# Scan layer: the output product in 128x128 pieces over all eight channel groups, copied by ScalarE, without half sums and without an addition on VectorE

## The chip, the cores and the metric

One Trainium2 chip, of which the kernel uses one core. The metric is the device time of one execution in microseconds; the kernel before took 5372.08 us (median of 3 runs, 5368.58 to 5372.79). The engines are called as in the profile: PE is TensorE, PEld its weight loads, DVE VectorE, ACT ScalarE, POOL GpSimd, SP SyncE, which issues the DMAs.

## The reference

Four layers follow each other on an input x of 8 sequences, 512 tokens, 512 features, all in fp32: two linear-attention layers, one softmax-attention layer and a selective state-space layer. Only the last one is touched. For each sequence b it computes, with E = 1024 channels and N = 16 states per channel:

```python
mz = x_ssm @ Wz.T + bz ; act_mx = silu(x_ssm @ Wx.T + bx)
z1 = mz @ Wc1.T + bc1 ; z1 = _ssm(z1, ...)                 # forward in time
z2 = flip(mz @ Wc2.T + bc2) ; z2 = flip(_ssm(z2, ...))     # backward in time
# _ssm: h = exp(delta * A) * h + delta * B * u ; y = sum_n h * C ; + u * Dp
out = (act_mx * z1 + act_mx * z2) @ Wf.T + bf + skip       # the output product
return x + gate * out
```

The output product multiplies, for each sequence, a 512x1024 array by a 1024x512 one.

## The kernel before

The kernel runs a prologue, three attention layers and a front part of the last layer (all before about 2630 us), and then `scan_layer` (line 2076), which takes the other half of the time. The front part leaves `x + gate * (bf + skip)` in `resid_d` and silu(mx) in `mx_d`.

`scan_layer` goes through 128 **slots**: 8 sequences (b), 2 directions (s), 8 groups of 128 channels (m), so 16 slots for a sequence; `where(slot)` gives (b, s, m). The program calls b a batch, and so does this text; slots are counted from 0 to 15 in a batch. A slot has 8 **chunks** (c) of two states each, and four **quads** of two chunks. All engines run through the slots in orders written out by hand and meet through semaphores only.

- **DVE** does the recurrences: 16 scans of 128x512 a slot (`scan`, L2607), reading the input from the PSUM pair `dbu[chunk % 2]` and the factors from `decay`. Between them stand `step_size` (L2553, in chunk 1), `scaled_input` (L2564, and L2569 when the next slot is of direction 1, in chunk 2), and the two additions of the sums of the slot before, `add_sums` and `add_others` (L2578, L2585, in chunk 4). In every odd slot from batch 1 on, between chunks 6 and 7, stands `output` (L2594).
- **PE** goes through iterations c. In iteration c it first computes the inputs of chunk c + 1 (`inputs`, L2450; it waits until DVE has scanned chunk c - 1, since there are two buffers), and then what stands in this iteration: half of `sums` (L2466) for c = 0 and 2, a whole one for c = 3 and 7, `z_product` of the next slot (L2423) for c = 1, `turn` (four transposes, L2430) and `output` (L2478) for c = 4, `dt_product` (L2405) for c = 5, and halves of `sums` for c = 5 and 6. `sums` waits for `weighted`.
- **POOL** multiplies each scanned quad by C (L2282, `weighted`), builds one eighth of the next direction's diagonals after quad 3 (L2249), multiplies a finished `y_sum` by silu(mx) after quad 2 (`gating`, L2259, in slots 9 to 15 and in slot 0 of the next batch), and in slots 5, 9, 13 and in slot 1 of the batch after the next it scales and adds an output tile after quad 1 (`output`, L2266 and L2269).
- **ACT** computes the factors (L2384, up to six ahead of the scans), the softplus of the step size (L2308 to L2315), copies (L2331, L2338), the direct term (L2324) and `half_output` (L2346).

The **output product** of batch b - 1 runs during batch b. It is cut into 8 pieces of 128 tokens by 256 features, a piece over two slots: in the even slot PE multiplies channel groups 0 to 3 into columns 0 to 255 of `z_bank` and ACT copies this half sum to `o_part`; in the odd slot PE multiplies groups 4 to 7 into the same columns and DVE adds both into `o_gated`. `z_bank` also holds the z product of each slot, so PE waits for the copy or the addition before the next `z_product` (L2417 to L2421). After two pieces POOL multiplies `o_gated` by the gate, adds it to the residual, and SP stores it. Batch 0 has no output work. The last batch's own product is the tail after the last scan, in `tail_output` (L2486), whose first part stands in iteration 1 of the last slot.

## Time and profile before

| what | value |
|---|---|
| median of 3 runs | 5372.08 us |
| profiled execution, its own time | 5372.22 us |
| its span on the core | 5370.4 us |
| granted clock of TensorE, mean over the span | 0.987 |
| busy share of the span: PE, DVE, ACT, POOL | 97%, 79%, 55%, 54% |

The shares are means over unlike halves: in the second half, which is the scan layer, the page's digits for PE, DVE and POOL are all 9, and those of ACT 7. A busy PE is not PE at its peak, since the ends of matmuls are modelled and overlap; where it matters, starts are compared, not durations. Each fp32 matmul of the program shows as two MATMUL records (and two weight loads), each transpose as one. On one engine, a record often ends some 0.09 us after the next one starts.

### The profile page before, as it was taken

The page shows a single profiled execution, that of the slowest core. Times are in us where ns is not written, and L with a number is a line of the kernel's source. Part 1 is how long each engine was busy: PE and PEld are TensorE (multiplying, and loading weights), DVE is VectorE, ACT ScalarE, POOL GpSimd, SP SyncE. Part 2 cuts the span into 40 slices and gives each one's busy share as a digit, 9 for nine tenths or more (in the row PEclk, how much of TensorE's full clock was granted, in tenths as well). Part 3 has the DMA queues.
Part 4 walks back from the last instruction along what each step waited for, and adds up shares of the span by engine and source line. Part 5 has one row for each costly group of instructions (what it writes and reads, how often), then busy time and mean ns, then how long its engine had stood idle before and what let it go on. Part 6 is the DMA issues. An engine that isn't in the chain of part 4 may idle for free.

```text
span 5370.4 us, 134609 instructions
## 1 busy us (share of the span) xinstructions
PE 5188.2 (97%) x56814; PEld 3089.2 (58%) x56814; DVE 4238.0 (79%) x6022; ACT 2928.1 (55%) x4944; POOL 2897.5 (54%) x948
## 2 busy tenths in 40 slices
PE   8899989998999999789999999999999999999999
PEld 3555545554455555444455666666666666666665
DVE  1466646664577777745499999999999999999997
ACT  0122222222466666612477777777777677776774
POOL 0011101110000000034499999999999999999997
PEclk9999999999999999989999999999999999999999
DMA  7222222222455554556411112111121111211111
GB/s 248 96 73 67 65 77 59 68 67 79 156 167 183 192 179 168 169 175 209 146 53 34 53 63 71 59 40 55 65 71 51 47 55 65 69 43 50 63 61 37
DMA packets 328126, 503.46 MB, mean 94 GB/s; under 512 B 47577, under 2 KB 189786, under 8 KB 317290
## 3 DMA queue, kind: packets, MB, share of 16 engines
q1 hardware_dynamic: 324642, 489.73, 27.8%
q8 instruction: 436, 7.14, 0.5%
q10 hardware_dynamic: 2896, 5.34, 0.3%
q14 instruction: 152, 1.25, 0.1%
HBM read 314.16 MB, written 142.00 MB: 85 GB/s over the span
## 4 chain that ended last, share of the span: by engine, by line
POOL 23%; PE 22%; DVE 3%; issue 3%; ACT 0%; POOLq 0%; DVEq 0%; ACTq 0%
POOL sc_state L2282 20%; PE wide L2450 8%; PE wide L2466 7%; PE wide L2423 5%; DVE sc_state L2607 3%; PE wide L2478 1%; POOL sc_diag L2249 1%; POOL sc_y_sum L2259 1%; PE wide L2430 1%; PE wide L2405 0%; POOL sc_resid L2269 0%; POOL sc_o_gated L2266 0%; PE wide L2486 0%; DVE sc_y_sum L2585 0%; ACT sc_decay L2384 0%
## 5 line engine op out<-in xcount | busy, mean ns | idle before, releaser
L2282 POOL TENSOR_TENSOR sc_state<-sc_state,sc_c_rows 128x2048 f32<-128x2048 f32 x512 | 2331.2, 4567 | 125.6 <-DVE sc_state L2607 124.4
L2607 DVE TENSOR_TENSOR_SCAN sc_state<-sc_decay,wide 128x512 f32<-128x512 f32 x2048 | 2336.2, 1200 | 31.3 <-PE wide L2450 24.2
L2450 PEld LDWEIGHTS wide<-sc_diag,sc_du_t 64*64 64x64 f32 x32768 | 1047.9, 133 | 525.9 <-issue 346.0
L2450 PE MATMUL wide<-sc_diag,sc_du_t 64*64 64x128 f32 x32768 | 1218.8, 272 | 18.4 <-DVE sc_state L2607 17.9
L2466 PE MATMUL wide<-sc_state,half 64*64 64x512 f32 x8192 | 1198.1, 591 | 2.5 <-POOL sc_state L2282 2.1
L2384 ACT ACTIVATE sc_decay<-sc_delta,neg_a 128x512 f32<-128x512 f32 x1024 | 723.6, 718 | 452.4 <-DVE sc_state L2607 447.4
L2384 ACT ACTIVATE sc_decay<-sc_delta_x,neg_a 128x512 f32<-128x512 f32 x1024 | 710.1, 717 | 286.8 <-DVE sc_state L2607 282.6
L2466 PEld LDWEIGHTS wide<-sc_state,half 64*64 64x64 f32 x8192 | 405.7, 133 | 162.9 <-issue 128.3
L2423 PE MATMUL wide<-set 128*128 128x512 f32 x1024 | 476.1, 608 | 0.0
L751 POOL TENSOR_SCALAR l_rstd<-l_mv 128x4 f32<-128x4 f32 x16 | 3.8, 234 | 564.6 <-DVE l_mv L948 564.6
L2423 PEld LDWEIGHTS wide<-set 128*128 128x128 f32 x1024 | 185.1, 191 | 208.7 <-issue 208.7
L1291 POOL TENSOR_SCALAR l_rstd<-l_mv 128x4 f32<-128x4 f32 x9 | 2.3, 257 | 488.2 <-DVE l_mv L1535 485.1
L1631 DVE CUSTOM_DVE_ANT_0 l_prob<-wide,l_mask_add 128x512 f32<-128x512 f32 x256 | 166.6, 688 | 101.6 <-PE wide L1445 101.6
L1461 PEld LDWEIGHTS wide<-ident,l_prob 128*128 128x128 f32 x1024 | 116.5, 142 | 198.5 <-issue 124.9
L542 PE MATMUL wide<-ahead_w,l_h_t 128*128 128x512 f32 x512 | 227.2, 602 | 1.7 <-ACT l_h_t L788 1.7
L533 PE MATMUL wide<-l_xn_t,ahead_x_wk 128*128 128x512 f32 x512 | 224.3, 596 | 1.9 <-issue 1.9
L542 PE MATMUL wide<-ahead_w,l_xn_t 128*128 128x512 f32 x512 | 222.5, 592 | 1.0 <-PEq L84 1.0
L542 PE MATMUL wide<-ahead_xn_wq,l_xn_t 128*128 128x512 f32 x512 | 222.5, 592 | 0.6 <-PEq L84 0.6
L1996 PE MATMUL wide<-fr_xn_t,fr_wx 128*128 128x512 f32 x512 | 222.8, 593 | 0.0
L1303 POOL TENSOR_SCALAR l_y_rstd<-l_y_mv 128x4 f32<-128x4 f32 x8 | 1.9, 234 | 404.4 <-DVE l_y_mv L1586 404.4
L1357 ACT ACTIVATE l_prob_t<-wide 128x512 f32<-128x512 f32 x256 | 149.6, 584 | 126.4 <-PE wide L1461 126.4
L1343 ACT ACTIVATE l_prob<-l_prob,l_s_max 128x512 f32<-128x512 f32 x256 | 184.1, 719 | 53.3 <-DVE l_s_max L1631 52.0
(258 smaller groups left out, 7490.7 us busy)
## 6 DMA issues: line engine op xcount, KB each, us to landing
l_prob_bt<-p_d SPq DMA_DIRECT2D x512, 128.0 KB
sc_c_rows<-c_d SPq DMA_DIRECT2D x64, 1024.0 KB, 4.7
p_d<-ahead_xs SPq DMA_DIRECT2D x112, 512.0 KB, 2.6
set<-wz_tiles SPq DMA_DIRECT2D x128, 256.0 KB, 2.7
x<-ahead_out SPq DMA_DIRECT2D x24, 1024.0 KB, 5.0
l_k_tm<-l_k_blocks SPq DMA_DIRECT2D x256, 64.0 KB, 2.0
ahead_x_wk<-x SPq DMA_DIRECT2D x16, 1024.0 KB, 7.4
sc_mx<-mx_d SPq DMA_DIRECT2D x64, 256.0 KB, 2.8
```

What stands on the lines that cost most here:

```text
L533: last = pe.matmul(bank_of(name, m)[:, :], weight[:, k, m * P:(m + 1) * P], xn_t[:, k, :], start=(k == 0), stop=(k == DT - 1))
L542: last = pe.matmul(bank_of(name, t)[:, :], src_t[:, k, t * P:(t + 1) * P], weight[:, k, :], start=(k == 0), stop=(k == DT - 1))
L1343: act.activation(prob[:, at, :], prob[:, at, :], ACT.Exp, scale=-1.0, bias=s_max[:, at:at + 1], accum_out=q_sum[b % 2][:, g % TT, h:h + 1] ...
L1357: act.activation(prob_t[:, step % PT_RING, i, :], t_bank, ACT.Copy).then_inc(pt_ready, 1)
L1631: dve.tensor_tensor_reduce(out=prob[:, at, :], in0=s_banks[i], in1=mask_add[b % 2][:, :], op0=ALU.add, op1=ALU.min, scale=-1.0, scalar=3.0e38,
L1996: last = pe.matmul(banks[6 + m % 2], wx[:, k, m * P:(m + 1) * P], xn_t[j][:, k, :], start=(k == 0), stop=(k == DT - 1))
L2282: pool.tensor_tensor(state[quad % STATES][:, :, :], state[quad % STATES][:, :, :], c_rows[(r * 4 + q) % ROWS][:, :, :], ALU.mult).then_inc ...
L2384: act.activation(decay[step % DECAYS][:, :], of[:, :], ACT.Exp, scale=neg_a[:, s, m, n:n + 1]).then_inc(decay_ready, 1)
L2423: last = pe.matmul(z_bank, w_z[slot % WZ][:, k, :], xn_t[:, k, :], start=(k == 0), stop=(k == DT - 1))
L2450: last = pe.matmul(to[cols_to, k, :, :], du_t[slot % 2][rows, k, of * 64:(of + 1) * 64], diag[r % 2][rows, c, k, :, :], start=True, stop=True)
L2466: ins = pe.matmul(acc[i][to * 64:(to + 1) * 64, :], half[g * 64:(g + 1) * 64, :], state[quad % STATES][g * 64:(g + 1) * 64, n, :], start=( ...
L2607: dve.tensor_tensor_scan(state[quad % STATES][:, step % 4, order], decay[step % DECAYS][:, order], pair[:, i, order], 0.0, ALU.mult, ALU.a ...
```

## The change

The output product is cut into 16 pieces of 128 tokens by 128 features, each over all eight channel groups at once and accumulated in PSUM. `pieces_at` gives the slots: piece 0 in slot 1, piece 1 in slot 2, and so on to piece 9 in slot 10; pieces 10 and 11 both in slot 11, 12 in slot 12, 13 in slot 13, 14 and 15 both in slot 14; none in slots 0 and 15. Pieces of one slot lie side by side in `z_bank`. ACT copies a slot's piece or pieces straight to `o_gated`; the buffer `o_part`, the semaphore `o_halved` and DVE's addition are gone. The wait for `out_ready` moves from DVE to ACT. POOL's output step moves from after quad 1 of slots 5, 9, 13 and 1 to after quad 0 of slots 5, 9, 12 and 15. SP's program is as it was.

```diff
@@ -2083,6 +2083,13 @@
...
     where = lambda slot: (slot // 16, slot // 8 % 2, slot % 8)
+    pieces_at = {at: [at - 1] for at in range(1, 11)}
+    pieces_at.update({11: [10, 11], 12: [12], 13: [13], 14: [14, 15]})
+    gated_at = {5: 0, 9: 1, 12: 2, 15: 3}
+
+    def copies(slot):
+
+        return max(slot // 16 - 1, 0) * len(pieces_at) + (sum(at <= slot % 16 for at in pieces_at) if slot >= 16 else 0)
 
@@ -2106,7 +2113,6 @@
...
         delta_x = sb("delta_x", [P, T])
-        o_part = sb("o_part", [P, 256])
         mx = [sb(f"mx{i}", [P, T]) for i in two]
@@ -2130,7 +2136,7 @@
...
         acc_drained, y_added, gated_ready = sem("acc_drained"), sem("y_added"), sem("gated_ready")
-        o_full, o_halved, o_drained = sem("o_full"), sem("o_halved"), sem("o_drained")
+        o_full, o_drained = sem("o_full"), sem("o_drained")
         o_scaled, out_ready = sem("o_scaled"), sem("out_ready")
@@ -2260,7 +2266,7 @@
...
                 def output(b, t):
-                    pool.wait_ge(o_drained, 2 * (b * TT + t + 1))
+                    pool.wait_ge(o_drained, b * len(pieces_at) + (4, 8, 11, 14)[t])
                     if t == 0:
@@ -2285,11 +2291,8 @@
...
                         gating(slot - 1)
-                    if q == 1 and b >= 1 and slot % 16 in (5, 9, 13):
-                        output(b - 1, slot % 16 // 4 - 1)
-                    if q == 1 and b >= 2 and slot % 16 == 1:
-                        output(b - 2, TT - 1)
-                output(B - 2, TT - 1)
+                    if q == 0 and b >= 1 and slot % 16 in gated_at:
+                        output(b - 1, gated_at[slot % 16])
                 gating(SLOTS - 1)
@@ -2320,7 +2323,7 @@
...
                         if b >= 2:
-                            act.wait_ge(o_full, (b - 2) * 4 * TT + (4 * TT - 1 if m < 4 else 4 * TT))
+                            act.wait_ge(o_full, (b - 1) * 4 * TT)
                         act.activation(y_sum[b % 2][:, m, :], z_bank, ACT.Identity, scale=cols[:, DPC + m:DPC + m + 1],
@@ -2339,11 +2342,12 @@
...
 
-                def half_output(piece):
-                    act.wait_ge(o_full, 2 * piece + 1)
-                    if piece >= 1:
-                        act.wait_ge(o_drained, piece)
-                    act.activation(o_part[:, :], z_bank[:, 0:256], ACT.Copy).then_inc(o_halved, 1)
+                def output_copy(b, pieces):
+                    act.wait_ge(o_full, b * 4 * TT + pieces[-1] + 1)
+                    if b * TT + pieces[0] // 4 >= 1:
+                        act.wait_ge(out_ready, b * TT + pieces[0] // 4)
+                    to = slice(pieces[0] % 4 * P, (pieces[-1] % 4 + 1) * P)
+                    act.activation(o_gated[:, to], z_bank[:, 0:len(pieces) * P], ACT.Copy).then_inc(o_drained, 1)
 
@@ -2363,8 +2367,8 @@
...
                             turned_du(slot + 1)
-                        if c == 5 and b >= 1 and slot % 2 == 0:
-                            half_output((b - 1) * 2 * TT + slot % 16 // 2)
+                        if c == 5 and b >= 1 and slot % 16 in pieces_at:
+                            output_copy(b - 1, pieces_at[slot % 16])
                         if c == 7 and slot + 2 < SLOTS:
@@ -2414,11 +2418,8 @@
...
                             pe.wait_ge(du_ready, slot)
-                        part = slot - 18
-                        if part >= 0 and part % 2 == 0:
-                            pe.wait_ge(o_halved, part // 2 + 1)
-                        if part >= 0 and part % 2 == 1:
-                            pe.wait_ge(o_drained, part // 2 + 1)
+                        if copies(slot - 2):
+                            pe.wait_ge(o_drained, copies(slot - 2))
                     for k in ks:
@@ -2469,14 +2470,14 @@
...
 
-                def output(b, piece, ks):
-                    t, h = piece // 2, piece % 2
-                    if b == 0 and piece == 0 and ks[0] == 0:
+                def output(b, piece, to):
+                    t, h = piece // 4, piece % 4
+                    if b == 0 and piece == 0:
                         pe.wait_ge(w_out_loaded, 16)
-                    pe.wait_ge(gated_ready, b * ET + ks[-1] + 1)
-                    for k in ks:
-                        last = pe.matmul(z_bank[:, 0:256], y_sum[b % 2][:, k, t * P:(t + 1) * P],
-                                         w_out[:, k, h * 256:(h + 1) * 256], start=(k == ks[0]), stop=(k == ks[-1]))
+                    pe.wait_ge(gated_ready, (b + 1) * ET)
+                    for k in range(ET):
+                        last = pe.matmul(z_bank[:, to * P:(to + 1) * P], y_sum[b % 2][:, k, t * P:(t + 1) * P],
+                                         w_out[:, k, h * P:(h + 1) * P], start=(k == 0), stop=(k == ET - 1))
                     last.then_inc(o_full, 1)
@@ -2516,9 +2517,10 @@
...
                         turn(slot + 1)
-                    if c == 4 and b >= 1:
+                    if c == 4 and b >= 1 and slot % 16 in pieces_at:
                         pe.wait_ge(z_direct, min(slot + 2, SLOTS))
-                        output(b - 1, slot % 16 // 2, range(slot % 2 * 4, slot % 2 * 4 + 4))
+                        for to, piece in enumerate(pieces_at[slot % 16]):
+                            output(b - 1, piece, to)
                     if c == 5 and slot + 2 < SLOTS:
@@ -2527,7 +2529,7 @@
...
                     if slot == SLOTS - 1 and c == 7:
-                        pe.wait_ge(o_drained, (B - 1) * 2 * TT)
+                        pe.wait_ge(o_drained, (B - 1) * len(pieces_at))
                         tail_output(1, range(0, ET - 1))
@@ -2584,15 +2586,6 @@
...
 
-                def output(b, piece):
-                    t, h = piece // 2, slice(piece % 2 * 256, (piece % 2 + 1) * 256)
-                    at = b * 2 * TT + piece
-                    dve.wait_ge(o_full, 2 * (at + 1))
-                    dve.wait_ge(o_halved, at + 1)
-                    if b * TT + t >= 1:
-                        dve.wait_ge(out_ready, b * TT + t)
-                    dve.tensor_tensor(o_gated[:, h], z_bank[:, 0:256], o_part[:, :], ALU.add).then_inc(o_drained, 1)
-
                 def scan(chunk, i):
@@ -2611,7 +2604,6 @@
...
                     slot, c = chunk // 8, chunk % 8
-                    b, s, m = where(slot)
                     scan(chunk, 0)
@@ -2622,8 +2614,6 @@
...
                         scaled_input(slot + 1)
-                    if c == 6 and b >= 1 and slot % 2 == 1:
-                        output(b - 1, slot % 16 // 2)
                 add_sums(SLOTS - 1)
...
                 dve.wait_ge(tail_loaded, (TT + 1) * 16)
```

## Rows read from the trace of the kernel before

**Rows 1.** Busy time by engine (--windows), batch 0 and batch 2; last: clock, DMA share, GB/s.

```profile
2643.00:2977.00 334.00, 317.61 (x5391) 189.25 (x5393) 331.03 (x328) 240.01 (x361) 313.78 (x88) 1.00 0.15 47
3320.00:3658.00 338.00, 337.58 (x5505) 225.34 (x5503) 334.88 (x337) 243.26 (x368) 325.74 (x97) 1.00 0.17 58
```

**Rows 2.** Operations of the output by tile or line: duration min/median/max, starts.

```profile
L2594 DVE TENSOR_TENSOR sc_o_gated<-wide,sc_o_part x56: 395/398/425, 3008.6 to 5335.4; 128x256 f32<-128x256 f32 x56
L2346 ACT ACTIVATE sc_o_part<-wide x56: 372/383/384, 2983.9 to 5309.1; 128x256 f32<-128x256 f32 x56
L2266 POOL TENSOR_TENSOR sc_o_gated<-sc_o_gated,sc_gate x28: 1268/1287/1332, 3089.5 to 5343.5; 128x512 f32<-128x512 f32 x28
L2269 POOL TENSOR_TENSOR sc_resid<-sc_resid,sc_o_gated x28: 1268/1280/1286, 3090.9 to 5344.9; 128x512 f32<-128x512 f32 x28
L2478 PEld LDWEIGHTS wide<-sc_w_out,sc_y_sum x128: 190/190/203, 3108.3 to 3427.2; 128*128 128x128 f32 x128
```

**Rows 3.** Timeline (start, duration, us) of DVE: step sizes, batch 0, slots 3-4, 10-11.

```profile
2701.07 0.72 DVE L2553 SCALAR_TENSOR_TENSOR sc_delta<-wide,ssm_cols,sc_soft 128x512 f32<-128x512 f32 x1
2721.80 0.73 DVE L2553 SCALAR_TENSOR_TENSOR sc_delta<-wide,ssm_cols,sc_soft 128x512 f32<-128x512 f32 x1
...
2846.81 0.72 DVE L2553 SCALAR_TENSOR_TENSOR sc_delta<-wide,ssm_cols,sc_soft 128x512 f32<-128x512 f32 x1
2867.76 0.73 DVE L2553 SCALAR_TENSOR_TENSOR sc_delta<-wide,ssm_cols,sc_soft 128x512 f32<-128x512 f32 x1
```

**Rows 4.** The same, batch 3: slots 2 to 5, then 11 to 15.

```profile
3691.01 0.73 DVE L2553 SCALAR_TENSOR_TENSOR sc_delta<-wide,ssm_cols,sc_soft 128x512 f32<-128x512 f32 x1
3712.23 0.72 DVE L2553 SCALAR_TENSOR_TENSOR sc_delta<-wide,ssm_cols,sc_soft 128x512 f32<-128x512 f32 x1
3733.46 0.72 DVE L2553 SCALAR_TENSOR_TENSOR sc_delta<-wide,ssm_cols,sc_soft 128x512 f32<-128x512 f32 x1
3754.36 0.72 DVE L2553 SCALAR_TENSOR_TENSOR sc_delta<-wide,ssm_cols,sc_soft 128x512 f32<-128x512 f32 x1
...
3881.00 0.72 DVE L2553 SCALAR_TENSOR_TENSOR sc_delta<-wide,ssm_cols,sc_soft 128x512 f32<-128x512 f32 x1
3902.28 0.73 DVE L2553 SCALAR_TENSOR_TENSOR sc_delta<-wide,ssm_cols,sc_soft 128x512 f32<-128x512 f32 x1
3923.23 0.72 DVE L2553 SCALAR_TENSOR_TENSOR sc_delta<-wide,ssm_cols,sc_soft 128x512 f32<-128x512 f32 x1
3944.61 0.73 DVE L2553 SCALAR_TENSOR_TENSOR sc_delta<-wide,ssm_cols,sc_soft 128x512 f32<-128x512 f32 x1
3965.85 0.72 DVE L2553 SCALAR_TENSOR_TENSOR sc_delta<-wide,ssm_cols,sc_soft 128x512 f32<-128x512 f32 x1
```

**Rows 5.** Timeline of PE, one piece of the product in batch 3, slot 10.

```profile
3869.69 1.89 PE L2478 MATMUL wide<-sc_w_out,sc_y_sum 128*128 128x256 f32 x8
3871.51 1.10 PE L2450 MATMUL wide<-sc_diag,sc_du_t 64*64 64x128 f32 x32
```

**Rows 6.** Timeline of PE: 128x128 weights with few moving columns, outside the scan layer.

```profile
173.70 7.28 PE L300 MATMUL wide<-pro_wdbc,pro_wz_all 128*128 128x96 f32 x64
329.75 3.29 PE L894 MATMUL wide<-l_k_tm,l_v_tm 128*128 128x128 f32 x28
2584.45 3.68 PE L1986 MATMUL wide<-fr_w_bc,fr_xn_t 128*128 128x64 f32 x32
```

**Rows 7.** Timeline of PE and DVE, batch 3, slot 10: inputs of chunk 7, its scan.

```profile
3874.92 0.28 PE L2450 MATMUL wide<-sc_diag,sc_du_t 64*64 64x128 f32 x2
3874.34 2.30 DVE L2607 TENSOR_TENSOR_SCAN sc_state<-sc_decay,wide 128x512 f32<-128x512 f32 x2
```

**Rows 8.** Timeline, last slot: the tail's first part on PE, then DVE's wait.

```profile
5318.57 5.42 PE L2486 MATMUL wide<-sc_w_out,sc_y_sum 128*128 128x512 f32 x12
5325.17 1.22 DVE L2607 TENSOR_TENSOR_SCAN sc_state<-sc_decay,wide 128x512 f32<-128x512 f32 x1 [3.24 <-PE wide L2450]
```

**Rows 9.** Timeline, batch 3, slot 13: POOL after its output step, and PE behind it.

```profile
3938.52 4.57 POOL L2282 TENSOR_TENSOR sc_state<-sc_state,sc_c_rows 128x2048 f32<-128x2048 f32 x1
3943.14 1.09 PE L2466 MATMUL wide<-sc_state,half 64*64 64x512 f32 x8 [0.34 <-POOL sc_state L2282]
```

## The prediction

> **What bounds the kernel now.** I read busy time by batch first. In batch 2 DVE is busy for 334.9 of 338.0 us, POOL for 325.7, PE nominally for all of it, ACT for 243 [rows 1]. The reader is to see that DVE has next to no idle time, that POOL has some 12 us, and that ACT has 95 us. TensorE's clock was granted in full (1.00) in both batches. So one microsecond less on DVE is a microsecond less in the slot, unless PE or POOL is right behind. Batch 0 does all the work of a batch but the output product, and there DVE is again nearly full (331.0 of 334.0) while PE drops to 317.6 [rows 1].
>
> How close PE is, the slot periods tell. I take the starts of `step_size`, one a slot. Without any output work a slot takes 2721.80 - 2701.07 = 20.73 us in direction 0 and 2867.76 - 2846.81 = 20.95 in direction 1, where DVE has one operation more [rows 3]. With output work the odd slots take 21.23 (slot 3) and 21.28 (slot 11), the even ones 20.90 (slot 4) and 20.95 (slot 12) [rows 4]. Two things follow. DVE's addition stands only in odd slots and costs 21.23 - 20.90 = 21.28 - 20.95 = 0.33 us, its 0.40 us [rows 2] less the usual overlap: it is paid in full. And PE's piece costs 0.17 in direction 0 (20.90 against 20.73) and nothing in direction 1 (20.95 twice). A piece is 1.82 us of PE, 3869.69 to 3871.51 [rows 5]; so PE had about 1.65 us of room at that place in direction 0 and at least 1.82 in direction 1, and the piece has eaten it. What is left in direction 1: the inputs of chunk 7 end at 3874.92 + 0.28 = 3875.20, and the second scan of that row, which is the first of chunk 7, starts at 3874.34 + 2.30 - 1.20 (estimate of one scan) = 3875.44 [rows 7]. With some 0.14 us for the hand-over, PE's remaining room is 0.10 us.
>
> **The change part by part.** Sums are made against the profiled execution, 5372.2 us (span 5370.4 and 1.8 around it), which is 0.1 above the median.
>
> *DVE's additions go.* 8 a batch, 7 batches, 56 [rows 2]; the one of the last slot stands behind the last quad that the tail waits for, so 55 count: 55 x 0.33 = **-18.2 us**. Bounds: 55 x 0.25 to 55 x 0.40.
>
> *Slots 0 and 15 lose PE's piece.* Direction 0 period, 20.90 to 20.73, in 13 slots (slot 0 of seven batches, slot 15 of six): **-2.2 us** (0 to -2.2).
>
> *POOL's output steps move.* A step is 1.29 + 1.28 us [rows 2]. After quad 1 it makes quad 2 late: in slot 13 that multiplication runs to 3938.52 + 4.57 = 3943.09, and PE then waits 0.34 us for it [rows 9]. Slot 13 takes 21.38 and slot 14 21.24, against 21.28 and 20.95 undisturbed, together 0.39; slot 2, behind the step of slot 1, takes 21.22 instead of 20.90, 0.32 [rows 4]. After quad 0, the step falls partly into the time in which POOL waits for quad 1, and quad 2 starts about 0.7 us earlier than now. I count both costs as gone: 6 x 0.39 + 6 x 0.32 = **-4.2 us**. Bounds: all of it, or as much again as a loss (+4), since slots 12 and 15 stand only three apart.
>
> *One piece of 128 columns.* It is 16 MATMUL records instead of 8, each with its own load of 128x128 weights. No row shows it at this place, but records with such weights and few moving columns stand elsewhere: 32 with 64 columns in 3.68 us, 64 with 96 in 7.28, 28 with 128 columns in 3.29 [rows 6]. Less about 0.27 for the last record, that is 0.110, 0.111 and 0.112 us from start to start, the same for 64, 96 and 128: the load sets it. Now it is (1.89 - 0.38) / 7 = 0.216 for 256 columns [rows 5]. A piece becomes 16 x 0.112 + 0.09 (the hand-over of rows 5) = 1.88 us against 1.82. In direction 1 the 0.06 fits into the 0.10 of room; in direction 0, where no room is left, slots 1 to 6 pay it, 42 x 0.06 = **+2.5 us**. Bounds: 0 and, with 0.15 a piece, +6.3.
>
> *Two pieces in slots 11 and 14.* 32 x 0.112 + 0.09 = 3.67 us, 1.85 more than now at the same place. PE is there in one unbroken row from the `z_product` on, and DVE cannot go past chunk 5 before `inputs` of chunk 6, which stands behind the pieces. Less the room of 0.10, DVE waits 1.75 us; afterwards DVE has no idle time out of which to make it up. 14 such slots: **+24.5 us**. That such an overload is passed on is shown in the last slot: there PE does 12 records of 512 columns (5.42 us) in the place of the 8 of `z_product`, 4 x 0.43 = 1.7 us more, while DVE lacks the step size and the scaled input, 1.3 us; 1.7 + 1.3 + the usual 0.25 to 0.39 is 3.2 to 3.4, and DVE waits 3.24 [rows 8]. Bounds of the second piece: from 0 (if there were again as much room as the first piece found) to 2.0 us, so 0 to +28. I take 1.75, because the room is measured at this very place.
>
> *ACT.* 14 copies of at most 0.383 us a batch for 8 [rows 2], at most 2.3 us more against its 95 idle. Its copy now waits for the end of all of PE's pieces, in the double slots 1.85 us later; behind it are queued the factors of the next slot, the exchange copy and the softplus. Six factors are ready ahead, which is three chunks, nearly 7 us of scans, so I count nothing; if that cover is gone, up to 1.85 us twice a batch would be added, but to a DVE that waits for PE anyway. The wait for `out_ready` moves to ACT: POOL's step of slot 5 ends, estimated, two chunks (5.2) + 4.57 + 2.57 = 12.4 us into the slot; the piece ended in slot 10 at 3871.51, 11.5 after the step size of its slot (3881.00 - 20.95 [rows 4, 5]), which itself stands behind three scans, 3.3 us: 14.8. It is met with 2 us to spare.
>
> *SP and the tail* stay: stores and residual loads keep their slots, and the tail waits for the multiplication of channel group 6 after the last quad 2, which nothing here moves.
>
> Sum: -18.2 - 2.2 - 4.2 + 2.5 + 24.5 = +2.4, so 5372.2 + 2.4 = 5374.6, and beside the median 5374.5 us: what DVE gives, the two double slots take back.
>
> **The rivals.**
>
> *A, the second piece finds room.* If PE's row of `inputs` were partly waiting rather than working, the second piece would cost 0.5 us or less: 5372.1 - 24.6 + 2.5 + 14 x 0.5 = 5357. For it: a busy PE includes pipelined time, and three of the five terms are gains. Against it: the 0.17 of direction 0 and the wait in rows 8.
>
> *B, slower, by PE's room in single slots.* If a record of a piece took 0.125 us or the first one of each group waited for its load, a piece would be 2.1 us, 0.25 over what now stands there; then direction 1 pays too. It decides once the piece exceeds 1.92 us. Six slots of direction 0 pay 0.25, six of direction 1 0.15, and the doubles 0.3 more each: 3.0 us a batch, 21 in all in place of 2.5, so 5374.5 + 18.5 = 5393. For it: 896 records in a mixed stream, where rows 6 are homogeneous. Against it: three lines that agree on 0.11.
>
> *C, the loads are not hidden.* A load of these weights shows as 0.190 us [rows 2]. If each record cost that much, a piece would take 3.1 us and a double slot 6.2, about 1.2 and 2.6 + 1.75 us over the room: 12 x 1.2 + 2 x 4.3 = 23 us a batch, 160 in all, and less the 24.6 of gains 5510 us. The present pieces speak against it, since loads of 0.190 and 256 columns together fit into 0.216 [rows 2, 5]. The Trainium skill (TensorE: Matmul & The Clock Gate, What overlaps and what doesn't) has it that a weight load overlaps running matmuls only when its row group differs, and here every load takes the whole array. By that rule load and columns would add up, and the halved moving width of this change would be a clear loss. This trace doesn't agree: 128x128 loads at 0.112 us from start to start [rows 6].
>
> *D, POOL.* Steps in slots 9, 12 and 15 with gating in each pile up, quad 2 of slots 12 and 15 comes late by 0.4 to 0.8 us beyond today's: 7 x 1.2 + 4.2 = 12.6 more, 5387. Against it: the stalls of slots 11 and 14 give POOL time just ahead of 12 and 15.
>
> **How the numbers follow.** A measurement of this kernel tells 0.2%, 10.7 us, from no change. Forecast (5362 to 5383) 0.60; A (below 5361) 0.21; B 0.12; C 0.02; D 0.05. Time: 5374.5. Faster is A, 0.21; slower is B, C and D, of which a little stays within 0.2%, 0.17; within 0.2%, 0.62. Range 5357 to 5388: down to A's value and up to D and the near part of B; its own range is 5366 to 5382.
>
> **What would show it.** Right: DVE 18 to 22 us less busy; even and odd single slots alike, 20.9 to 21.0 us; slots 0 and 15 at 20.7 to 20.8; slots 11 and 14 at 22.7, with DVE idle before chunks 6 and 7 by PE's L2450; product records 0.112 us apart; no wait of PE for POOL. Wrong: slots 11 and 14 near 21 us (A), records above 0.12 (B, C), PE waiting for `weighted` in slots 13, 15 or 0 (D), or factors late after a double copy.

## The result, and the profile after

The changed kernel takes 5392.69 us (median of 6 runs, 5391.84 to 5395.09), the kernel before 5371.9 (6 runs, 5368.58 to 5373.24): ratio 1.004, 95% interval 1.0027 to 1.0053, so about 21 us slower. That is above the stated range of 5357 to 5388, and at 0.4% it is more than the 0.2% by which the prediction told a change from none.

Four rows of the page of the changed kernel: busy times, and the chain that ended last by engine and line.

```profile
span 5390.5 us, 136355 instructions
PE 5199.0 (96%) x57710; PEld 3147.6 (58%) x57710; DVE 4230.3 (78%) x5966; ACT 2937.4 (54%) x4986; POOL 2900.3 (54%) x948
...
PE 45%; DVE 4%; issue 1%; POOL 0%; ACT 0%; DVEq 0%; POOLq 0%; ACTq 0%
PE wide L2451 16%; PE wide L2467 14%; PE wide L2424 9%; PE wide L2479 4%; DVE sc_state L2600 3%; PE wide L2431 1%; PE wide L2409 1%; DVE sc_y_sum L2587 0%; PE wide L2487 0%; DVE sc_y_sum L2580 0%; POOL sc_state L2288 0%; ACT sc_decay L2388 0%; ACT sc_du_t L2334 0%; DVEq L2599 0%; POOLq L2149 0%
```

The chain now has PE at 45% and nothing else above 4%; before it had POOL at 23% and PE at 22%. That share did not make POOL the bound: in batch 3 POOL waited 11.8 us for DVE's scans, and the experiment without POOL's output step, below, gets back 5 us. DVE is busy only 8 us less, not 18 to 22 as forecast (4238.0 before). The 56 operations of 0.40 us are gone, and a scan's record is as long as before (mean 1200 ns in both); but the records of the scan layer overlap each other by 196 us in sum instead of 208, so less of the saving shows in the busy time.

The view that tells where the time went is one that the prediction did not use: the starts of PE's `z_product`, one in each slot. First the kernel before in batch 3: slots 3 to 6, then slots 10 to 13, in direction 1; last DVE in slot 5, where the inputs of chunk 3 come behind the `z_product`. Columns: start, duration, us.

```profile
3712.47 3.70 PE L2423 MATMUL wide<-set 128*128 128x512 f32 x8
3733.54 3.70 PE L2423 MATMUL wide<-set 128*128 128x512 f32 x8
3754.60 3.70 PE L2423 MATMUL wide<-set 128*128 128x512 f32 x8
3775.68 3.70 PE L2423 MATMUL wide<-set 128*128 128x512 f32 x8
...
3860.11 3.70 PE L2423 MATMUL wide<-set 128*128 128x512 f32 x8
3881.18 3.70 PE L2423 MATMUL wide<-set 128*128 128x512 f32 x8
3902.34 3.70 PE L2423 MATMUL wide<-set 128*128 128x512 f32 x8
3923.40 3.70 PE L2423 MATMUL wide<-set 128*128 128x512 f32 x8
...
3759.48 3.44 DVE L2607 TENSOR_TENSOR_SCAN sc_state<-sc_decay,wide 128x512 f32<-128x512 f32 x3 [0.39 <-PE wide L2450]
```

From slot 3 to 6 PE goes round in 21.07, 21.06 and 21.08 us, in even and odd slots alike, whether DVE has an addition or not. The 21.23 and 20.90 of [rows 4] are this one period read at DVE: their sum is 42.13, twice 21.065. DVE has its addition in every other slot and is 0.16 late or early around PE's even beat. In direction 1 it is 21.07, 21.16 and 21.06: here PE is now and then held back by 0.1, since DVE's pair of slots with an addition takes 2 x 20.95 + 0.33 = 42.23. The list of waits says the same. In batch 0 (2660 to 2970 us) PE waited for DVE's scans 28 times, 11.8 us in all; in batch 3 (3600 to 3940) not once (waits under 0.15 us are not listed), while DVE waited for PE eight times, 2.8 us. The same view of the changed kernel in batch 3, slots 9 to 15, and the step sizes that answer to [rows 4] (slots 14, 15, 0 and 1, then slot 14 a batch later):

```profile
3845.62 3.70 PE L2424 MATMUL wide<-set 128*128 128x512 f32 x8
3866.75 3.70 PE L2424 MATMUL wide<-set 128*128 128x512 f32 x8
3887.87 3.70 PE L2424 MATMUL wide<-set 128*128 128x512 f32 x8
3910.78 3.70 PE L2424 MATMUL wide<-set 128*128 128x512 f32 x8
3931.90 3.70 PE L2424 MATMUL wide<-set 128*128 128x512 f32 x8
3953.03 3.70 PE L2424 MATMUL wide<-set 128*128 128x512 f32 x8
3975.93 3.70 PE L2424 MATMUL wide<-set 128*128 128x512 f32 x8
...
3611.87 0.73 DVE L2555 SCALAR_TENSOR_TENSOR sc_delta<-wide,ssm_cols,sc_soft 128x512 f32<-128x512 f32 x1
3634.86 0.73 DVE L2555 SCALAR_TENSOR_TENSOR sc_delta<-wide,ssm_cols,sc_soft 128x512 f32<-128x512 f32 x1
3655.76 0.73 DVE L2555 SCALAR_TENSOR_TENSOR sc_delta<-wide,ssm_cols,sc_soft 128x512 f32<-128x512 f32 x1
3676.58 0.73 DVE L2555 SCALAR_TENSOR_TENSOR sc_delta<-wide,ssm_cols,sc_soft 128x512 f32<-128x512 f32 x1
...
3952.70 0.73 DVE L2555 SCALAR_TENSOR_TENSOR sc_delta<-wide,ssm_cols,sc_soft 128x512 f32<-128x512 f32 x1
```

PE's beat with one piece is now 21.12 us, and that of a double slot 22.91 (3887.87 to 3910.78) or 22.90; the slots without a piece pass in 20.90 and 20.82 at DVE. A batch takes 3952.70 - 3611.87 = 340.83 us. For the kernel before the row of slot 14 of batch 2 stands here, and that of batch 3 in [rows 4] (3944.61): 338.29 us.

```profile
3606.32 0.73 DVE L2553 SCALAR_TENSOR_TENSOR sc_delta<-wide,ssm_cols,sc_soft 128x512 f32<-128x512 f32 x1
```

Seven batches of 2.54 us make 17.8 of the 20.1 us between the two spans. Another 1.8 is there before any output work: the scaled input of slot 1 starts at 2643.91 before and at 2645.67 after, in code that the change leaves alone. The `z_product` ahead of it took 4.31 us before and 5.84 after, at a mean granted clock of 0.90 and 0.50 from 2640 to 2644. The delay belongs to the execution and not to the change: batch 0 takes 334.9 us in the changed kernel, but 333.3 in its two variants without second pieces and with fifteen slots, and 334.8 in the variant of the kernel before with half of PE's output work, all below.

The piece and the double slot of the changed kernel, on PE (batch 3, slot 4, then slot 11) and DVE behind the double:

```profile
3749.58 1.95 PE L2479 MATMUL wide<-sc_w_out,sc_y_sum 128*128 128x128 f32 x16
...
3897.44 3.74 PE L2479 MATMUL wide<-sc_w_out,sc_y_sum 128*128 128x128 f32 x32
...
3902.36 2.33 DVE L2600 TENSOR_TENSOR_SCAN sc_state<-sc_decay,wide 128x512 f32<-128x512 f32 x2 [1.46 <-PE wide L2451]
3904.88 1.22 DVE L2600 TENSOR_TENSOR_SCAN sc_state<-sc_decay,wide 128x512 f32<-128x512 f32 x1 [0.19 <-PE wide L2451]
```

16 records in 1.95 us and 32 in 3.74 are (1.95 - 0.27) / 15 = 0.112 us from start to start, as [rows 6] had it. DVE waits 1.46 us before chunk 6 and 0.19 before chunk 7, both for PE's inputs.

### The profile page after: what moved, and what is told of

Read it like the earlier page. It is cut to its first block, busy times and chain, and to the rows that moved or that the text cites. A ratio compares the mean times of both kernels' runs of the same rounds, so it can differ in the third digit from the quotient of the medians.

```text
span 5390.5 us, 136355 instructions
## 1 busy us (share of the span) xinstructions
PE 5199.0 (96%) x57710; PEld 3147.6 (58%) x57710; DVE 4230.3 (78%) x5966; ACT 2937.4 (54%) x4986; POOL 2900.3 (54%) x948
## 4 chain that ended last, share of the span: by engine, by line
PE 45%; DVE 4%; issue 1%; POOL 0%; ACT 0%; DVEq 0%; POOLq 0%; ACTq 0%
PE wide L2451 16%; PE wide L2467 14%; PE wide L2424 9%; PE wide L2479 4%; DVE sc_state L2600 3%; PE wide L2431 1%; PE wide L2409 1%; DVE sc_y_sum L2587 0%; PE wide L2487 0%; DVE sc_y_sum L2580 0%; POOL sc_state L2288 0%; ACT sc_decay L2388 0%; ACT sc_du_t L2334 0%; DVEq L2599 0%; POOLq L2149 0%
## 5 line engine op out<-in xcount | busy, mean ns | idle before, releaser
L2451 PEld LDWEIGHTS wide<-sc_diag,sc_du_t 64*64 64x64 f32 x32768 | 1066.1, 133 | 502.1 <-issue 335.4
L2479 PE MATMUL wide<-sc_w_out,sc_y_sum 128*128 128x128 f32 x1792 | 216.1, 275 | 0.0
```

The lines of the kernel that those rows point to most:

```text
L2451: last = pe.matmul(to[cols_to, k, :, :], du_t[slot % 2][rows, k, of * 64:(of + 1) * 64], diag[r % 2][rows, c, k, :, :], start=True, stop=True)
L2479: last = pe.matmul(z_bank[:, to * P:(to + 1) * P], y_sum[b % 2][:, k, t * P:(t + 1) * P], w_out[:, k, h * P:(h + 1) * P], start=(k == 0), ...
```

## The experiments

Theory P: PE sets the period of every slot that carries a piece, before as after. A slot takes the longer of PE's round (21.06 us with a piece of 256 columns and four groups, 21.12 with one of 128 and eight) and DVE's (20.73 or 20.95, and on average half of 0.33 more with the additions), and what PE leaves idle in an empty slot is not made up in a full one. Theory D, the prediction's: DVE sets it, and the addition is paid in full. All kernels stand beside runs of the kernel before on the same chip (5371.9 to 5372.3); the changed kernel was not run again beside them, so its 5392.69 is compared across rounds. A line with three dots in an edit marks code left out.

### Take DVE's addition away, the pieces as before

```diff
-                    if c == 6 and b >= 1 and slot % 2 == 1:
-                        output(b - 1, slot % 16 // 2)          # DVE
...
+                        if c == 5 and b >= 1 and slot % 2 == 1:
+                            second_output((b - 1) * 2 * TT + slot % 16 // 2)   # ACT: z_bank to o_gated
```

> The kernel before with one edit: in odd slots ACT copies the second half sum from z_bank straight to o_gated and DVE adds nothing; the half sum of channel groups 0 to 3 is left out of the output. PE's pieces stay 128x256 over 16 slots. Theory P (PE sets the period with one piece a slot, 21.06 us from the before trace, and the 20.90 and 21.23 of even and odd slots are only one period of 42.13 read at DVE): no gain in direction 0, at most 0.06 us a slot in direction 1, so 5368 to 5373 us. Theory D, that of the prediction (the addition is paid in full, 0.33 us, 55 times): 5372 - 18 = 5354 us.

Measured: 5368.14 us (11 runs, 5366.23 to 5371.77), ratio 0.9993 (0.9984 to 1.0002). 55 additions of 0.33 us are gone and some 4 us come back, with 1 still inside the interval. Theory D is out by 14 us. But ACT, which now writes `o_gated`, waited 13.7 us a batch for POOL, up to 3.7 at a time, and that could have hidden something. So the next but one.

### Move POOL's output step alone

```diff
-                    if q == 1 and b >= 1 and slot % 16 in (5, 9, 13):
+                    if q == 0 and b >= 1 and slot % 16 in (5, 9, 13):
...
-                    if q == 1 and b >= 2 and slot % 16 == 1:
+                    if q == 0 and b >= 2 and slot % 16 == 1:
```

> The kernel before with one edit: POOL's output step stands after quad 0 instead of after quad 1 in slots 5, 9, 13 and 1. If the 0.39 us of slots 13 and 14 and the 0.32 of slot 2 come from quad 2 being late, as the prediction had it, they go: 5372 - 4 = 5368 us, and PE no longer waits for POOL in slots 13 and 2. If those slots are slow for another reason, or if PE would be late there anyway: 5372.

Measured: 5371.86 us (11 runs), ratio 1.0001 (0.9992 to 1.001). No gain, and the trace has the same late quad 2 in slot 13 with the step moved. POOL and PE of this kernel there:

```profile
3934.96 9.11 POOL L2282 TENSOR_TENSOR sc_state<-sc_state,sc_c_rows 128x2048 f32<-128x2048 f32 x2
...
3944.12 1.09 PE L2466 MATMUL wide<-sc_state,half 64*64 64x512 f32 x8 [0.37 <-POOL sc_state L2282]
```

POOL runs quads 1 and 2 back to back (x2), ends at 3944.07, and PE waits 0.37 us where it waited 0.34 [rows 9]. The step was moved into a place where POOL has no idle time either, since gating has already made it late.

### Both together

```diff
-                        output(b - 1, slot % 16 // 2)          # DVE
...
+                            second_output((b - 1) * 2 * TT + slot % 16 // 2)   # ACT
...
-                    if q == 1 and b >= 1 and slot % 16 in (5, 9, 13):
+                    if q == 0 and b >= 1 and slot % 16 in (5, 9, 13):
...
```

> e1_no_dve_add and e2_pool_q0 together: ACT copies both half sums (the half of groups 0 to 3 is left out of the output), and POOL's output step stands after quad 0. In e1 ACT waited 13.7 us a batch for POOL's step before it could write o_gated; here that wait is gone, so if it hid a gain of the missing additions, the gain shows. Theory P (PE's period of 21.06 us): 5363 to 5369 us. Theory D (additions paid in full, e1 spoiled by the new wait): 5354 us.

Measured: 5368.35 us (11 runs, 5367.3 to 5372.43), ratio 0.9995 (0.9986 to 1.0004). The wait in the first experiment had hidden nothing. This kernel has no addition on DVE; its `z_product` in batch 3, and its step sizes of slot 14 in batches 2 and 3:

```profile
3732.26 3.70 PE L2432 MATMUL wide<-set 128*128 128x512 f32 x8
3753.32 3.70 PE L2432 MATMUL wide<-set 128*128 128x512 f32 x8
3774.39 3.70 PE L2432 MATMUL wide<-set 128*128 128x512 f32 x8
...
3604.78 0.73 DVE L2562 SCALAR_TENSOR_TENSOR sc_delta<-wide,ssm_cols,sc_soft 128x512 f32<-128x512 f32 x1
3942.59 0.72 DVE L2562 SCALAR_TENSOR_TENSOR sc_delta<-wide,ssm_cols,sc_soft 128x512 f32<-128x512 f32 x1
```

In direction 0 PE's beat is 21.06 and 21.07 us, to the hundredth what it was with the additions. A batch takes 337.81 us instead of 338.29: the eight additions of a batch are worth 0.48 us together, not 2.6, and the trace puts it in direction 1, where PE's slots of 21.1 to 21.2 us are now 21.07. There Theory P holds only nearly: in the kernel before DVE's pair of slots, 42.23, was the longer one by 0.1.

### Put a DVE operation into the changed kernel

The first form took both operands from SBUF.

```diff
+                    if c == 6 and slot >= 16 and slot % 2 == 1:
...
+                        dve.tensor_tensor(spare[:, :], w_out[:, 0, 0:256], w_out[:, 1, 0:256], ALU.add)
```

> The changed kernel with one thing added: in each odd slot from batch 1 on DVE adds two 128x256 arrays of SBUF between chunks 6 and 7, where the kernel before had its addition; nothing uses the result. Theory P: DVE has room in every slot that carries pieces, so only slot 15 of each batch (no piece) pays some 0.3 us: 5392.7 + 2 = 5395, at most 5397. Theory D: paid in full, 56 x 0.33 = +18, 5411 us.

Measured: 5534.74 us (5 runs), ratio 1.0302 (1.0288 to 1.0316), 142 us slower than the changed kernel and far from both theories. It did not test them: the operation took 1.2 to 3.5 us, median 2.8, instead of 0.4. POOL and DVE of this kernel at one such place:

```profile
3729.40 4.56 POOL L2289 TENSOR_TENSOR sc_state<-sc_state,sc_c_rows 128x2048 f32<-128x2048 f32 x1 [0.39 <-DVE sc_state L2601]
...
3731.46 2.78 DVE L2621 TENSOR_TENSOR sc_spare<-sc_w_out 128x256 f32<-128x256 f32 x1
```

POOL's multiplication ends at 3733.96, and DVE's operation, started in the middle of it, at 3734.24, 0.28 us later; all 56 start beside a multiplication of POOL and end 0.28 or 0.29 us after it. The second form has one operand in PSUM, as the addition of before:

```diff
+                        dve.wait_ge(o_drained, copies(slot))
+                        dve.tensor_tensor(spare[:, :], z_bank[:, 0:256], w_out[:, 1, 0:256], ALU.add).then_inc(spared, 1)
```

> The changed kernel with DVE's operation of before put back as idle work: in each odd slot from batch 1 on it adds 128x256 of z_bank (PSUM) and 128x256 of SBUF into an unused buffer, between chunks 6 and 7; PE waits for it before the next z_product but one, long after. It should take 0.40 us, as L2594 did, where the one of e4_dummy_dve with both operands in SBUF took 2.8. Theory P: hidden in the slots with pieces, about 0.3 us in slot 15 of each batch: 5393 to 5398 us. Theory D: 5411 us.

Measured: 5394.02 us (4 runs, 5387.73 to 5395.77), ratio 1.0042 (1.0027 to 1.0058); the operation takes 0.395 to 0.400 us. The changed kernel has 5392.69 without it, 1.3 us less, though the four runs lie 8 us apart. The traces are sharper: a batch takes 341.23 us instead of 340.83, and slot 15, which has no piece, 21.23 instead of 20.90. That is 7 x 0.40 = 2.8 us for 22 us of DVE work, about what Theory P says and far from the 18 of Theory D: in the slots with a piece DVE had the room.

### Take the second piece of the double slots away

```diff
-                    for k in range(ET):
+                    groups = 1 if to else ET
+                    for k in range(groups):
...
```

> The changed kernel with one edit: the second piece of slots 11 and 14 has only channel group 0, so 2 records instead of 16 (the output lacks groups 1 to 7 there); copies and waits are as in the changed kernel. PE does 14 x 0.112 = 1.57 us less in each of 14 slots. Theory P: the doubles are on PE's path in full, 5392.7 - 22 = 5371, period of slots 11 and 14 21.3 us. If the doubles were not where the time goes (another rival: the 128-column pieces slow every slot), less than 10 us would come back: above 5383.

Measured: 5371.06 us (11 runs, 5369.26 to 5372.79), ratio 0.9999 (0.999 to 1.0008). 14 x 14 records of 0.112 us are 22.0; the median falls by 21.6. Without the doubles the change would have cost nothing, and gained nothing.

That the medians agree so closely is partly luck: in the traces the time from batch 1 to the end falls by 19.1 us. PE's double slots go from 22.91 to 21.35 us, as expected, but slots 12 and 15, whose code is the same, grow from 21.12 and 20.81 to 21.21 and 21.22. Slot 15 on PE in batch 3, from `z_product` to `z_product`:

```profile
3966.72 3.70 PE L2424 MATMUL wide<-set 128*128 128x512 f32 x8
...
3986.05 1.09 PE L2467 MATMUL wide<-sc_state,half 64*64 64x512 f32 x8 [0.30 <-POOL sc_state L2288]
...
3987.94 3.70 PE L2424 MATMUL wide<-set 128*128 128x512 f32 x8
```

PE waits for POOL here, behind POOL's step of slot 15. In the changed kernel it does not: its stall of 1.8 us in slot 14 gives POOL the time to catch up.

### Spread the pieces over fifteen slots

```diff
-    pieces_at.update({11: [10, 11], 12: [12], 13: [13], 14: [14, 15]})
-    gated_at = {5: 0, 9: 1, 12: 2, 15: 3}
+    pieces_at.update({11: [10, 11], 12: [12], 13: [13], 14: [14], 15: [15]})
+    gated_at = {5: 0, 9: 1, 12: 2}        # the last one in slot 1, two batches on
...
+        y_of = lambda b, m: y_first[b % 3][:, :] if m == 0 else y_sum[b % 2][:, m - 1, :]
...
```

> The changed kernel with piece 15 in slot 15, alone, instead of in slot 14 beside piece 14, so one double slot (11) and one slot without a piece (0). For this channel group 0 of y_sum has three buffers in turn, and POOL's last step of a batch stands in slot 1 of the batch after the next. Theory P: a slot with one piece 21.12 us, the double 22.9, slot 0 about 20.85: 339.5 us a batch against 341.0, 5392.7 - 11 = 5382. If a double slot costs only what the empty slot saves: 5393.

Measured: 5385.76 us (9 runs, 5383.34 to 5386.7), ratio 1.0024 (1.0014 to 1.0034). One double fewer is worth 7 us, where 11 were expected. The double itself is gone (slot 14 now 21.20 at DVE); what took the rest is slot 2 with 21.81 instead of 21.20, behind POOL's last step, which stands in slot 1 again. PE waits for POOL's multiplication three times a batch there (0.8 and 0.4 us in all), which it does not in the changed kernel.

### Make the pieces wide and the slots uneven

```diff
+    pieces_at = {1: [0], 3: [1], 5: [2], 7: [3], 9: [4], 11: [5], 12: [6], 14: [7]}
...
-                        last = pe.matmul(z_bank[:, to * P:(to + 1) * P], y_sum[b % 2][:, k, t * P:(t + 1) * P],
-                                         w_out[:, k, h * P:(h + 1) * P], start=(k == 0), stop=(k == ET - 1))
+                        last = pe.matmul(z_bank[:, 0:256], y_sum[b % 2][:, k, t * P:(t + 1) * P],
+                                         w_out[:, k, h * 256:(h + 1) * 256], start=(k == 0), stop=(k == ET - 1))
...
```

> The changed kernel with 8 pieces of 128x256 over all eight groups, in slots 1, 3, 5, 7, 9, 11, 12 and 14, none in the others. PE's columns and their time are those of the kernel before (128 records of 0.216 us a batch), DVE adds nothing. Theory P: a slot with a piece takes 21.12 - 1.88 + 3.55 = 22.8 us, one without 20.85, DVE's own: 349 us a batch, 5372 + 76 = 5448. If PE could make up in the empty slots what it lost in the full ones (a bound by sums over a batch): 338, 5372 or less.

Measured: 5442.94 us (4 runs, 5441.8 to 5445.69), ratio 1.0133 (1.0117 to 1.0148). The same 128 records a batch as before, and 71 us more, against 76 expected. Its periods in direction 0 are 22.80 us at PE's `z_product` in slots with a piece and 20.72 in those between (at DVE 22.53 and 20.99): it is not only PE's work in a batch that counts, but how evenly it lies.

### Half of PE's output work, with and without the addition

```diff
-                    for k in ks:
+                    for k in ks[0:2]:
...
```

The second kernel is the one without additions above, with this edit.

> The kernel before with half of PE's output work left out: each half piece has two channel groups instead of four (groups 2, 3, 6 and 7 are missing in the output), 4 records of 0.216 us less a slot, 0.86 us. DVE's additions stay. Theory P (the slower of PE, 21.06 - 0.86 = 20.20, and DVE, 20.73 or 20.95 plus 0.33 in every other slot): now DVE sets the pace, 20.90 on average in direction 0 and 21.12 in direction 1, about 336.5 us a batch, 5372 - 12 = 5360. If PE's work were beside the path, as the prediction had it for direction 1: no change there, -8 x 0.17 a batch, 5362 too; the pair with e8b decides.

> e5_no_add_pool_q0 with the same half of PE's output work left out. The difference to e8a_light_pe is DVE's addition (and ACT's copy). Theory P: with PE off the path the addition is worth its full 0.33 us, 55 x 0.33 = 18 us, where it was worth about 4 with PE at full load: e8a - 18, near 5341. If the addition is hidden by something else than PE (ACT, POOL), it stays at about -4: 5356.

Measured: 5364.7 us with the additions (11 runs, 5363.28 to 5366.35; ratio 0.9987, 0.9978 to 0.9996) and 5349.66 without (5 runs, 5347.15 to 5351.6; ratio 0.9959, 0.9945 to 0.9972). With PE off the path the additions are worth 15.0 us; with PE at full load the same edit was worth 4. Two step sizes in batch 3 of each kernel, with the additions and then without:

```profile
3708.96 0.73 DVE L2553 SCALAR_TENSOR_TENSOR sc_delta<-wide,ssm_cols,sc_soft 128x512 f32<-128x512 f32 x1
3730.01 0.73 DVE L2553 SCALAR_TENSOR_TENSOR sc_delta<-wide,ssm_cols,sc_soft 128x512 f32<-128x512 f32 x1
```

```profile
3704.69 0.73 DVE L2562 SCALAR_TENSOR_TENSOR sc_delta<-wide,ssm_cols,sc_soft 128x512 f32<-128x512 f32 x1
3725.41 0.73 DVE L2562 SCALAR_TENSOR_TENSOR sc_delta<-wide,ssm_cols,sc_soft 128x512 f32<-128x512 f32 x1
```

21.05 us for an odd slot with the addition, 20.72 without: the addition is 0.33 us, as [rows 4] had it. Both absolute times came out above the forecast, by 5 and 9 us. In the first I had left out that slots 13 to 2 keep what POOL costs them; in the second slots 14 and 2 grow to 21.57 and 21.7 us, as DVE and PE, now faster, meet POOL's backlog there.

### Leave POOL's output step out

```diff
-                    pool.tensor_tensor(o_gated[:, :], o_gated[:, :], gate[:, :], ALU.mult).then_inc(o_scaled, 1)
-                    pool.wait_ge(o_scaled, b * TT + t + 1)
...
-                    pool.tensor_tensor(resid[t % 2][:, :], resid[t % 2][:, :], o_gated[:, :], ALU.add
-                                       ).then_inc(out_ready, 1)
+                    pool.sem_inc(out_ready, 1)
```

> The kernel before without POOL's two operations of the output step (neither the gate nor the product reaches the output; the residual is stored as loaded); waits and signals stay. If the 0.39 us of slots 13 and 14 and the 0.32 of slot 2 are POOL's, as PE's wait of 0.34 us says, they go, 5372 - 4 = 5368, and these slots take 21.28, 20.95 and 20.90; moving the step (e2) could not show it, since in slots 13 and 1 POOL has no idle time ahead of quad 1 either. If they are not POOL's: 5372.

Measured: 5367.12 us (11 runs, 5365.62 to 5371.49), ratio 0.9992 (0.9983 to 1.0001). The median falls by 5.1 us, where 4 were expected, though the interval still holds 1. The slots agree. Step sizes of slots 12 to 15 in batch 3, and before them that of slot 15 in batch 2:

```profile
3625.99 0.72 DVE L2550 SCALAR_TENSOR_TENSOR sc_delta<-wide,ssm_cols,sc_soft 128x512 f32<-128x512 f32 x1
...
3900.30 0.72 DVE L2550 SCALAR_TENSOR_TENSOR sc_delta<-wide,ssm_cols,sc_soft 128x512 f32<-128x512 f32 x1
3921.25 0.72 DVE L2550 SCALAR_TENSOR_TENSOR sc_delta<-wide,ssm_cols,sc_soft 128x512 f32<-128x512 f32 x1
3942.52 0.72 DVE L2550 SCALAR_TENSOR_TENSOR sc_delta<-wide,ssm_cols,sc_soft 128x512 f32<-128x512 f32 x1
3963.47 0.72 DVE L2550 SCALAR_TENSOR_TENSOR sc_delta<-wide,ssm_cols,sc_soft 128x512 f32<-128x512 f32 x1
```

Slot 13 takes 21.27 and slot 14 20.95, where [rows 4] have 21.38 and 21.24. A batch takes 3963.47 - 3625.99 = 337.48 us instead of 338.29, so POOL's step costs the kernel before 0.8 us a batch, some 5.6 in all.

## Why the prediction was wrong, point by point

**The additions, -18.2 us: the step that failed.** The prediction took the difference of neighbouring slots, 21.23 - 20.90, for what the addition costs the kernel, and called it paid in full. It is what the addition costs a slot at DVE, but DVE gets it back in the next one: PE's beat is 21.06 us in both. The price of 0.33 was right (it is 21.05 against 20.72 once PE is light); its place was not. In direction 0 it was off the path by the pair, since DVE's pair, with additions, needs 2 x 20.73 + 0.33 = 41.79 us and PE's 42.13. In direction 1 DVE's pair is 42.23, so a gain of about 0.1 a pair was to be had. Measured, all additions together are worth 0.48 us a batch, 3.4 in all (338.29 against 337.81), in place of 18.2. The measured 5392.7 less this term is 5374.5, the predicted time, but that is chance: the term was too large by 14.8 us, and the other 3.4 are smaller misses of both signs, below, and the delay in batch 0.

**PE's cost of 0.17 in direction 0 and "nothing" in direction 1.** The prediction read these off the even slots, 20.90 against 20.73 and 20.95 twice, as PE's piece on top of DVE's period. But in direction 0 an even slot at DVE is short because the odd one was long, and in direction 1 the additions stretch DVE's pair to 42.23 and so hide a PE whose own beat of 21.06 is above DVE's 20.95. PE had no room in direction 1 either, beyond what the additions themselves made for it.

**The room of 0.10 us at chunk 7, and "PE is there in one unbroken row".** Both were read off, and both say that PE is full. The prediction drew from them that a second piece costs everything, but not that then nothing DVE saves can count. The waits of the kernel before said so too: PE, which had waited 11.8 us for DVE in batch 0, no longer waited for it in batch 3.

**The two double slots, +24.5 us: right.** They cost 22.905 - 21.065 = 1.84 us each, 25.8 in all; the forecast had 1.75. The stall came where it was forecast, ahead of chunks 6 and 7.

**One piece, 16 records at 0.112: the spacing was right**, and with it 21.12 against 21.06 a slot. But all 12 single slots pay the 0.06, not six: 5.0 us (7 x 12 x 0.06) instead of 2.5.

**Slots 0 and 15, -2.2 us: too small.** At PE's beat two slots took 42.13, and now 41.54 at PE's `z_product` and 41.72 at DVE: some 0.4 to 0.6 us a batch, 3 to 4 in all. The saving counts from PE's 21.06, not from 20.90.

**POOL's step, -4.2 us: the gain came, by another way than argued.** The step cost the kernel before 0.8 us a batch, some 5.6 in all, and in the changed kernel PE does not wait for POOL's multiplication in any batch with output work. The move to quad 0 did not do it; alone it changed nothing. What did is rival D's counter-argument, the stalls of slots 11 and 14 that let POOL catch up: with the second pieces taken away and POOL's steps left where they are, PE waits for POOL again, and slots 12 and 15 grow by 0.09 and 0.41 us. The kernel with fifteen slots points the same way in slot 2, but there POOL's last step has moved as well.

Together, a batch: +3.69 (doubles), +0.72 (singles), -0.59 (empty slots), -0.81 (POOL), -0.48 (additions) = +2.53, and 2.54 is measured.

**The rivals.** B gave the right time, 5393, by a wrong mechanism: no record was longer than 0.112. Its point "direction 1 pays too" was right, and for a reason that it did not name, that PE had no room in any slot. A is out by the double slots, C by the spacing of the records, and D because PE never waits for POOL; its mechanism is real all the same, as slots 12 and 15 without the stalls show. Inside the scan layer, too, records with 128x128 loads and 128 columns follow each other at 0.112 us, less than the 0.19 us that a load alone shows. The Trainium skill (TensorE: Matmul & The Clock Gate, What overlaps and what doesn't) would have had loads add to columns unless the row groups differ; this trace disagrees again.

**A better version?** None was found that beats the kernel before by more than a measurement can tell. The best complete one is the kernel before itself. An even beat of PE, 16 x 21.065 = 337.0 us a batch, would gain 9 us in all; that is an estimate, and it needs both POOL's waits and DVE's additions gone, since without POOL's step alone a batch still takes 337.5.

## What to carry to other kernels

When two engines are both nearly full, the difference between neighbouring slots tells what one engine does in a slot, not what the kernel pays: read the period at each engine, over a whole turn of the pattern. Here the engine whose beat stayed even while the other's alternated was the one that set it. Work of an engine that sets the beat has to lie evenly, for most of what it leaves idle in an empty slot is lost, and what is added in a full one is paid. Before counting a saved operation as time, look for another engine that has no room at the same place. A busy share could not tell them apart here: DVE was busy for 99% of a batch and still did not set the pace in direction 0.

## What the runs showed of the hardware

A DVE addition of 128x256 with both operands in SBUF takes 1.2 to 3.5 us beside POOL's multiplication and ends 0.28 us after it, in all 56 cases; the same with one operand in PSUM takes 0.40 beside the same work, and ends before it. The 56 operations of the first kind cost 142 us. The Trainium skill (SBUF — State Buffer, SBUF: two separate sides) says that GpSimd and a VectorE operation with two SBUF inputs lock a pair of ports against each other for a whole instruction; this trace agrees.

Records with 128x128 fp32 weights follow each other at 0.110 to 0.112 us, for 64, 96 and 128 moving columns alike, and at 0.216 for 256. So below 128 columns it is not the columns that set the spacing; that it is the weight load is the likely reading and was not tested by itself. Cutting a product from 256 to 128 columns costs PE 3 to 4% more time for the same columns (1.79 us for 16 records against 1.73 for 8), not more.
